# Idle-time products on TensorE around the attention stages of a four-layer kernel

## The edit

Products of the 128x128 identity with itself, written to banks that hold nothing needed at that time, are added in three places. At the end of the plain projection 64 of them follow the value products, after a wait for ScalarE's second copy. At the begin of each attention stage, plain and rotary, 24 of them stand before the first find. After each find or turn of the lead 2 more are issued. The lead has 40 finds and turns in the plain stage and 32 in the rotary stage, so this is 80 and 64 products.

```diff
 CLOCK_STEPS, CLOCK_TAIL, CLOCK_SCAN, CLOCK_FIRST = 8, 16, 16, 24
+CLOCK_PLAIN, CLOCK_LEAD, CLOCK_FIND = 64, 24, 2
...
         self.w, self.bias, self.tri = weights.w, weights.bias, weights.tri
+        self.ident = io["sb_ident"]
...
                 mm.then_inc(v_mm, 1)
+                pe.wait_ge(qk_ready, 2)
+                keep_clock(pe, pq[:, 0, :], router.ident, CLOCK_PLAIN)
...
                 pe.wait_ge(stacks.ones_in, 16)
-                for e in order:
+                keep_clock(pe, score[:, NSC - 1, :], router.ident, CLOCK_LEAD)
+                lead_left = order.index(("score", 0, 0, 0))
+                for i, e in enumerate(order):
                     if e[0] == "find":
                         find(e[1])
+                        if i < lead_left:
+                            keep_clock(pe, score[:, NSC - 1, :], router.ident, CLOCK_FIND)
```

## The computation

```python
# block 3, plain attention (16 heads of 8, 1024 tokens in this kernel)
xd = (x @ W_down).reshape(b, t, h, s)
keys    = jnp.einsum('bthk,hik->bthi', xd, tokeys) * scale
queries = jnp.einsum('bthk,hik->bthi', xd, toqueries) * scale
values  = jnp.einsum('bthk,hik->bthi', xd, tovalues)
dot  = jnp.einsum('bqhs,bkhs->bhqk', queries, keys)
attn = jax.nn.softmax(dot, axis=-1)
out  = jnp.einsum('bhqk,bkhs->bqhs', attn, values).reshape(b, t, e) @ W_unify + b_unify
# experts on the same input, top 4 of 16; block 4: rotary, causal, top 2 of 8
act = jax.nn.silu(g) * u
y   = jnp.einsum('teh,te->th', jnp.einsum('tei,ehi->teh', act, down_proj), combine)
```

## The kernel as it stood

| | before |
|---|---|
| time, median of 2 runs | 1174.7 us (1174.3 to 1175.09) |
| time of the profiled execution | 1175.29 us |
| span of its slowest core | 1173.5 us (cores 1162.6 to 1173.5) |
| PE busy | 1018.5 us, 87% |
| DVE busy | 698.2 us, 59% |
| ACT busy | 485.7 us, 41% |
| granted TensorE clock, slices 22 to 24 of 40 | 0.7, 0.5, 0.6 |
| granted TensorE clock, slices 32 to 35 of 40 | 0.9, 0.7, 0.7, 0.8 |
| reduce of a find, DVE a_mx<-a_ring | 659 ns |

### One profiled run, no edit

How to read it: one execution, slowest core, us unless ns; L and a number is a source line. 1 busy time by engine, 2 the same in 40 slices (tenths; PEclk the granted TensorE clock), 3 DMA queues, 4 the chain that set the end, 5 groups by cost and what they waited for, 6 DMA issues and landing times. The chain is left out here.

```text
span 1173.5 us, 12433 instructions; the slowest of 8 cores (1162.6 to 1173.5 us)
## 1 busy us (share of the span) xinstructions
PE 1018.5 (87%) x3970; PEld 417.9 (36%) x3970; DVE 698.2 (59%) x1157; ACT 485.7 (41%) x848; POOL 251.7 (21%) x402
## 2 busy tenths in 40 slices
PE   8956567898999999999995699999998566999994
PEld 4322222564333444344444122233332142444431
DVE  5789999674233333333334668888893365766623
ACT  4564434403224333433334046666667241245451
POOL 0146764500000000000000122333321011533321
PEclk8988999888887999999997569999999778999997
DMA  4513220406100000000004654000000245260000
GB/s 112 77 49 106 71 72 19 127 1 197 58 0 1 0 1 1 0 1 0 1 0 126 122 102 77 5 6 6 6 6 6 72 121 141 43 167 6 6 5 17
DMA packets 25225, 56.64 MB, mean 48 GB/s; under 512 B 9265, under 2 KB 11946, under 8 KB 22882
## 3 DMA queue, kind: packets, MB, share of 16 engines
q1 hardware_dynamic: 23624, 55.68, 18.8%
q0 software_dynamic: 1536, 0.16, 0.1%
HBM read 50.86 MB, written 3.23 MB: 46 GB/s over the span
## 5 line engine op out<-in xcount | busy, mean ns | idle before, releaser
L2400 DVE TENSOR_REDUCE a_mx<-a_ring 128x1 f32<-128x512 f32 x352 | 218.4, 659 | 52.2 <-PE a_ring L2306 37.0
L1367 DVE TENSOR_TENSOR f_hid<-f_pw,f_sg 128x512 f32<-128x512 f32 x160 | 106.9, 688 | 209.3 <-PE f_pw L1215 107.4
L2366 ACT ACTIVATE a_prob<-a_score 128x512 f32<-128x512 f32 (+3 forms) x384 | 184.6, 548 | 100.1 <-PE a_score L2323 60.4
L1308 ACT ACTIVATE f_sg<-f_pg 128x512 f32<-128x512 f32 x162 | 96.3, 597 | 201.7 <-PE f_pg L1255 201.6
L2306 PE MATMUL a_ring<-e_kst,e_qst 72*128 72x512 bf16 x352 | 138.8, 406 | 32.6 <-DMA e_qst<-scratch2q 19.2
L2323 PE MATMUL a_score<-e_qst,e_kst 75*128 75x512 bf16 (+3 forms) x384 | 132.5, 360 | 6.5 <-ACT a_prob L2366 5.4
L1224 PE MATMUL f_acc<-f_hid,f_late 128*128 128x512 f32 x216 | 115.8, 620 | 0.0
L1255 PE MATMUL f_pg<-xn,f_late 128*128 128x512 f32 x216 | 113.9, 610 | 1.9 <-ACT f_sg L1308 1.9
L1858 POOL MEMSET vst<- 128x2048 f32 x2 | 3.6, 1804 | 422.0 <-POOLq L64 422.0
L2340 PE MATMUL a_acc<-a_prob,vst 128*32 128x512 f32 (+3 forms) x768 | 93.8, 561 | 0.0
L1733 DVE SCALAR_TENSOR_TENSOR e_sg<-e_th,a_ring 128x512 f32<-128x512 f32 x50 | 34.4, 688 | 85.4 <-ACT e_th L1719 85.4
(11 more groups left out here) (348 smaller groups left out, 1311.5 us busy)
## 6 DMA issues: line engine op xcount, KB each, us to landing
ms_c_sb<-c_table SPq DMA_DIRECT2D x16, 512.0 KB, 3.8
e_w<-in_e_w SPq DMA_DIRECT2D x10, 768.0 KB, 9.0
f_late<-in_e_w SPq DMA_DIRECT2D x6, 1152.0 KB, 14.3
wide<-table SPq DMA_DIRECT2D x32, 128.0 KB, 4.7
e_early<-in_e_w SPq DMA_DIRECT2D x3, 1152.0 KB, 9.4
e_kst<-scratch2k SPq DMA_DIRECT2D x36, 64.0 KB
e_qst<-scratch2q SPq DMA_DIRECT2D x12, 192.0 KB
e_kst<-scratch3k SPq DMA_DIRECT2D x36, 64.0 KB
```

Source lines behind the costliest of these rows:

```text
L1308: act.activation(sg[:, k % BUF, :], pg[:, k % 2, :], ACT.Silu).then_inc(sg_ready, 1)
L1367: dve.tensor_tensor(hid[:, k % BUF, :], pw[:, r % QUAD, :], sg[:, k % BUF, :], ALU.mult).then_inc(hid_ready, 1)
L2366: act.activation(prob[:, g % 2, hh, lows[g]:CH], score[:, n % NSC, 0:CH - lows[g]], ACT.Exp, scale=scale).then_inc(prob_ready, 1)
L2400: dve.tensor_reduce(mx[:, hh, qt, half:half + 1], slot[:, 0:k1 - k0], AX.X, ALU.max).then_inc(ring.emptied, 1)
```

## Forecast, written ahead of the run

VectorE was taken to pace the plain lead, TensorE to be the bound after it. 1174.7 - 1 - 6 - 1.5 + 4.5 = 1170.7 us, taken as about 1171.5 us, range 1165.5 to 1178.5; within 2%: 0.97.

## Timing with the edit

The edit cost 0.56% of the run time.

| | before | changed |
|---|---|---|
| median | 1175.9 us | 1183.0 us |
| ratio, 95% interval | | 1.0056 (1.0041 to 1.0070) |
| profiled execution | 1175.29 us | 1181.06 us |
| spans of its cores | 1162.6 to 1173.5 us | 1174.3 to 1179.2 us |
| PE busy, slowest core | 1018.5 us | 1071.7 us |

A forecast was written before the change was run, and what follows sets the result against it.

The forecast's parts named there:

- a gain of 7 us: Plain block: about 1 us from transposes and expert products at half clock, 6 us behind the lead.
- 0.117 us for a product: Price of one added product at full clock, taken as 3.73/32 us.
- The products do not delay the start: Before plain attention, 19.2 us idle for the query-stack transfer: neither the 64 nor the 24 products delay the start.
- The plain lead: VectorE's 0.66 us reduce sets the pace; a find and two products, about 0.45 us, hide; 80 products cost nothing.
- The gain behind the plain lead: After the plain lead TensorE is the bound; with clock kept 14.5 us shrink to about 8.5, 6 us gained; called shaky.
- The rotary lead: 64 products add 7.5 us; 3.8 us are idle and take perhaps 3 us; 4.5 us lost.
- 1.5 us back for the clock: First 6 us of the rotary lead run at clock 0.63; at full clock about 1.5 us gained.
- The net of the rotary block: Rotary lead's two terms in the sum: 1.5 us gained by full clock, 4.5 us lost to products.
- strongest rival: Clock falls at the same place, the 6 us stay lost, rotary lead pays its full 7.5 us: about 1179 us.

## Afterwards

### Why the prediction was wrong

The prediction said 1171.5 us, between 1165.5 and 1178.5, and a small gain; the changed kernel took 1183.0 us, 0.56% more than before. The main cause: the products of the rotary block stand on TensorE ahead of work that waits for it, and take far more than they return. They took 3.9 us at the start of the attention stage and 7.0 us in its lead (the finds and turns ahead of the first score product), and gave 1.9 us back through the clock. Alone they made the kernel 1.0066 (1.0038 to 1.0093) of the time before, while those of the plain block alone gave 1.0007 (0.9981 to 1.0032). The forecast missed by as much in the plain block, where it had a gain of 7 us: its stretches sum to -0.6 us, because a later start and a longer lead took back 5.4 us.

**One call was costed at half its price.** The prediction divided 3.73 us by 32 and took 0.117 us for a product. Those 32 are records, and an f32 product leaves two of them. The trace of the kernel before already had it: where the source asks for 24 calls it lists 48, for 16 calls 32, and the 3.73 us themselves are those of 16 calls. These are lines of the kernel before, of PE's helper products by tile (duration in ns, min/median/max, then first and last start):

```profile
L107 PE MATMUL n_mean<-average x48: 273/275/275, 10.5 to 15.7; 128*128 128x128 f32 x48
L107 PE MATMUL ms_p_y<-average x32: 273/275/275, 206.3 to 209.8; 128*128 128x128 f32 x32
```

In the changed kernel 64 calls took 14.46 us, 0.226 us each, and between two finds two calls took 661.77 - 661.33 = 0.44 us. The Trainium skill's page "FP8 and Floating Point Precision", section "TensorE Precision Notes", says that true FP32 takes 4 passes through the array, and the Trainium skill's page "TensorE: Matmul & The Clock Gate", section "Wait — 56ns, not 53.3ns?", gives 55.6 ns from start to start for 128 columns on the fast clock. An estimate from these two is 4 x 55.6 = 222 ns. The trace agrees, with 0.22 us.

**"The products do not delay the start" was wrong.** The prediction said that the 64 and 24 products fit into the idle time before the first find. In the plain block 19.2 us were idle. The 64 calls ran from 640.38 to 654.84 us, to within a microsecond of the begin of the attention stage, and the 24 behind the barrier took 5.6 us more. The first find came right behind them. The start went from 29.9 to 32.9 us after the projection's begin. In the rotary block the idle time was 8.3 to 10.4 us, but the barrier lies inside it, and the 24 calls can only start behind it; partly at half clock they took 7.0 to 8.5 us, and the start went from 26.3 to 30.2 us. With the products between the finds alone the rotary start was 26.9 us, so it was these 24 and not the transfers. In the plain block the first find came without idle time behind the products, 31.2 to 32.9 us after the projection's begin, on every core of every trace with them; in the traces without them it came after 28.6 to 32.1 us. The medians of the five traces with them are 31.2 to 32.9 us, of the three without 29.9 to 30.9 us, so the 3.0 us between the two kernels is more than such products mostly cost there.

**The plain lead was not free.** The prediction had VectorE pace it at 0.66 us, the duration of one reduce, with 0.45 us of TensorE's work under it. But the reduces overlap: in the kernel before, weight loads that wait for them start every 0.60 us (DVE's own row has five reduces in 3.07 us). These are weight loads of the kernel before, with start, us, and idle time before them and its releaser:

```profile
659.12 0.10 PEld L2306 LDWEIGHTS a_ring<-e_kst,e_qst 72*128 72x128 bf16 x1 [0.49 <-DVE a_mx L2400]
659.72 0.10 PEld L2306 LDWEIGHTS a_ring<-e_kst,e_qst 72*128 72x128 bf16 x1 [0.50 <-DVE a_mx L2400]
660.31 0.10 PEld L2306 LDWEIGHTS a_ring<-e_kst,e_qst 72*128 72x128 bf16 x1 [0.49 <-DVE a_mx L2400]
```

And a find with two calls takes 0.22 + 0.44 = 0.66 us of TensorE. So the lead went from VectorE's pace to TensorE's. With one call per find it took 25.8 us, and with two 29.9 us, both at a clock of 1.00: the second 40 calls cost 4.1 us. At 0.06 us for each of 40 finds and turns the difference in pace alone would give 2.4 us, an estimate; the rest was not taken apart. Before, the lead took 27.5 us with half the clock in most of it, so the change cost it 2.4 us.

**The gain behind the plain lead came, but not on every core.** The prediction gave 6 us for the clock being kept there; the medians of the cores fell by 5.3 us in the stretch up to the 33rd score product and by 0.7 us in the three scores ahead of it. It needs the products between the finds: with the 64 and 24 alone the stretch took 33.8 us, near the 34.1 of before; with those between the finds alone 28.8 us. The Trainium skill's page "TensorE: Matmul & The Clock Gate", section "HAM oscillation — how this bites in real kernels", tells of a clock that falls while TensorE waits for transfers and makes the next work start cold. The traces agree for the starts: with a wait of 19.3 us ahead the first find took 0.58 us, and behind the 24 products 0.38 us. But in the lead of the kernel with the 64 and 24 alone the fall came without such a wait, between finds with 0.21 us of idle time each.

**The rotary lead was mis-sized.** The prediction took 4.5 us for it, from 7.5 us of products and 3 us of idle time, and 1.5 us back for the clock. The 64 calls cost 64 x 0.22 = 14.1 us. Without them and at full clock (the kernel with the products at the starts alone, on four cores) this lead took 43.2 us, of which PE was busy for 39.05 us; with them it took 50.2 us with PE busy throughout: 7.0 us more, so about half of their time was hidden. That is more than the 4.2 us in which PE stood idle: its busy time counts 0.38 us for a find, though the next product starts 0.22 us behind it. The first half of them hid best: with 32 calls the lead took 45.3 us, 2.1 us more, and the second 32 cost 4.9 us. Against the 45.1 us of before, a part of which ran at half clock, this is +5.1 us. The 1.5 us that the prediction gave back for the clock were measured at 1.9. The net of the rotary block was forecast at +3 us and measured at +9.0 us, of which 3.9 were the start that the prediction had at nothing.

The prediction named as its strongest rival a clock that falls again behind the plain lead, together with a rotary lead that pays 7.5 us. The first half came true on three of eight cores, where that stretch took 30.2 to 33.4 us at a clock of 0.85 to 0.94; on the other five it had clock 1.00 and took 28.8 us. The rotary lead paid 7.0 us. The rival's 1179 us still left out the starts, and the plain lead it had as free.

Left open: whether the plain block's products gain anything in the time of the whole kernel. Its stretches sum to -0.6 us in the changed kernel, and the timing can't tell 2 us less from 4 us more. Open too is why the clock fell behind the plain lead on some cores and not on others of the same kernel.

### What to carry to other kernels

Before you pad an idle stretch, find out what releases the work behind it and how long the padding may be, barriers included, and take the price of one padding call from the time of its records divided by the number of calls in the source, not by the number of records. Padding has something to win where the clock is low and TensorE is the bound next: behind the plain lead 6 us came back, of which the padding ahead took 5.4. Where the trace shows a granted clock of 1.00 and TensorE busy for nine tenths, as in most of the rotary lead, there is no clock to win: 64 calls cost 7.0 us there. And look at every core: the gain that the slowest one had was missing on three others, in part or almost wholly. For the pace of an engine take the distance of starts, not the duration of an instruction.

### What the runs showed of the hardware

With the products at the starts alone the clock fell from full to half 4.3 to 6.0 us into the plain lead (on core 1 after 5.4 us, a find 0.39 us, the next 0.61 us), though TensorE had no idle gap longer than 0.25 us in it until then. With the same products at the starts and one added call per find, or two, it stayed full through the lead on all eight cores.

Behind the lead, where nothing is added, it stayed full with one call on three of eight cores. With two calls it stayed full there on five of eight in the changed kernel, on all eight without the products at the starts, and on seven and four of eight in two traces of the kernel with the plain block's products alone. So what held it varied from core to core in the same program. From half clock a plain lead with two calls per find brought it back to full in 3.0 to 5.3 us on the eight cores.
